# Scores ahead of the turned tile in TensorE's step of a first attention

**Profile.** The page is one execution under the profiler, slowest core; times in us unless marked ns, Lnnn a source line. Parts: engine busy times, 40 slices in busy tenths (PEclk is TensorE's granted clock), DMA queues, the critical chain, the costliest instruction groups (busy, mean ns, idle before and its releaser), DMA issues. The chain is left out here.

```text
span 880.8 us, 14779 instructions
## 1 busy us (share of the span) xinstructions
PE 734.8 (83%) x5026; PEld 346.4 (39%) x5026; DVE 760.4 (86%) x1493; ACT 668.3 (76%) x1418; POOL 179.5 (20%) x206
## 2 busy tenths in 40 slices
PE   6789989988887889632369999999989999999995
PEld 2333333333333333212233121111247666766664
DVE  5999999999999886477777999999658899899986
ACT  3898999899999635623156888888868878878884
POOL 0000000000000000000009617000024545545563
PEclk9799999899999899955579999999999999999998
DMA  4111111111131050170001001000000000000000
GB/s 161 46 63 37 36 53 56 37 36 41 68 91 57 1 155 1 38 251 0 1 12 61 2 1 37 28 11 1 2 1 2 2 1 15 1 2 13 1 14 13
DMA packets 34090, 31.92 MB, mean 36 GB/s; under 512 B 4896, under 2 KB 29728, under 8 KB 34016
## 3 DMA queue, kind: packets, MB, share of 16 engines
q1 hardware_dynamic: 33872, 30.85, 10.8%
q10 hardware_dynamic: 144, 0.13, 0.1%
HBM read 14.13 MB, written 1.05 MB: 17 GB/s over the span
## 5 line engine op out<-in xcount | busy, mean ns | idle before, releaser
L373 DVE TENSOR_REDUCE neg_max<-PS 128x2 f32<-128x1024 f32 x128 | 155.8, 1217 | 4.8 <-PE PS L231 4.7
L892 DVE TENSOR_REDUCE neg_max<-PS 128x2 f32<-128x1024 f32 x128 | 149.5, 1220 | 8.3 <-PE PS L687 7.0
L1809 POOL CAST exp_ring<-exp_ring 128x512 f16<-128x512 f32 x144 | 116.4, 809 | 188.0 <-ACT exp_ring L1788 187.6
L832 ACT ACTIVATE exp_ring<-PS 128x512 f32<-128x512 f32 x256 | 137.4, 601 | 18.5 <-PE PS L727 18.3
L1902 DVE TENSOR_TENSOR exp_ring<-exp_ring 128x512 f16<-128x512 f32 x144 | 105.1, 747 | 13.2 <-POOL exp_ring L1809 5.6
L1729 PE MATMUL PS<-w_high,exp_ring 128*128 128x128 f16 x576 | 103.9, 219 | 12.0 <-DVE exp_ring L1902 11.3
L1783 ACT ACTIVATE exp_ring<-PS 128x512 f32<-128x512 f32 x144 | 85.8, 596 | 32.7 <-PE PS L1717 28.1
L240 PE MATMUL PS<-ident,exp_ring 128*128 128x128 f32 x512 | 84.8, 290 | 25.1 <-ACT turned L315 24.6
L1732 PE MATMUL PS<-w_high,exp_ring 128*128 128x128 f16 x576 | 103.7, 219 | 0.0
L1731 PE MATMUL PS<-w_low,exp_ring 128*128 128x128 f16 x576 | 103.7, 219 | 0.0
L305 ACT ACTIVATE exp_ring<-PS,neg_max 128x512 f32<-128x512 f32 x128 | 90.8, 709 | 13.2 <-DVE neg_max L373 11.3
(11 more groups left out here) (305 smaller groups left out, 1330.3 us busy)
## 6 DMA issues: line engine op xcount, KB each, us to landing
q_stack<-qk_parts SPq DMA_DIRECT2D x57, 128.0 KB, 2.3
k_stack<-qk_parts SPq DMA_DIRECT2D x57, 128.0 KB, 2.3
qk_parts<-in_piwT SPq DMA_DIRECT2D x1, 2048.0 KB, 9.1
w_stage<-in_fcT SPq DMA_DIRECT2D x8, 256.0 KB, 4.6
w_stage<-in_prT SPq DMA_DIRECT2D x8, 256.0 KB, 4.0
x_transposed<-in_xT SPq DMA_DIRECT2D x4, 256.0 KB, 4.8
V<-in_patT SPq DMA_DIRECT2D x1, 512.0 KB, 4.9
spread<-in_spread SPq DMA_DIRECT2D x1, 512.0 KB, 5.7
```

What stands on the lines that cost most here:

```text
L373: nc.vector.tensor_reduce(M.nm0[:, n % 4, :], PS[:, bank:bank + 2, :], AX.X, ALU.max, negate=True)\
L832: nc.scalar.activation(M.Pr[:, n % RING, :], PS[:, 4 + n % 3, :], ACT.Exp, scale=A.scale).then_inc(exp_done, 1)
L892: nc.vector.tensor_reduce(cols, PS[:, bank:bank + 2, :], AX.X, ALU.max, negate=True).then_inc(freed, 1)
L1809: nc.gpsimd.tensor_copy(M.hh[n % A.Q], M.sq[n % A.SB]).then_inc(hi_done, 1)
```

**Starting point.**

| what | value |
| --- | --- |
| median of 3 runs | 884.88 us |
| the profiled execution's own time | 882.78 us |
| its span in the trace | 880.8 us |
| mean granted TensorE clock | 0.933 |
| busy over the span: VectorE, TensorE, ScalarE, GpSimd | 760.4, 734.8, 668.3, 179.5 us |
| first and last start of the take (L315) | 26.8 and 300.9 us |
| maxima (L373): 128 | 155.8 us, 1217 ns each, 4.8 us idle before them |
| joins (L390): 128 | 94.9 us, 742 ns each, no idle before them |
| takes (L315): 128 | 80.0 us, 625 ns each, 12.1 us idle before them |
| scores (L231): 256 matmuls | 81.3 us, 402 ns each, 14.1 us idle before them |
| turns (L240): 512 transposes | 84.8 us, 290 ns each, 25.1 us idle before them |

**Reference program.**

```python
dots = jnp.einsum('bhqd,bhkd->bhqk', q, k)          # 16 maps per sequence
attn_w = jax.nn.softmax(dots, axis=-1)
attn_w = attn_w.reshape(B, H, 2, T, T)
attn_w = attn_w[:, :, 0] - lam * attn_w[:, :, 1]    # two maps joined
attn = jnp.einsum('bhqk,bhkd->bhqd', attn_w, v)
...
```

**Change tried.** In each step of TensorE's loop the two score maps of step n+2 are issued first and the turn of the tile of step n-4 behind them. The waits inside `scores` and `turn`, the tiles, the banks and the other engines' programs stay the same. The two groups of matmuls trade places in TensorE's stream:

```diff
             for n in range(-A.LEAD, END + 8):
+                if n + A.LEAD < N:
+                    scores(n + A.LEAD)
                 if 0 <= n - A.TURN < N:
                     turn(n - A.TURN)
-                if n + A.LEAD < N:
-                    scores(n + A.LEAD)
                 piece = A.product(n)
                 if piece is not None:
                     product(*piece)
```

**After the run.** Slower: a run takes 4.3% more time than it did.

The changed kernel takes 928.87 us (median of 5 runs, 920.42 to 929.75); the kernel before, run beside it, takes 894.04 us (5 runs, 884.35 to 911.49). The ratio, which leaves out the run of 911.49 us as a slow one, is 1.0429, 95% interval 1.0382 to 1.0476: slower by about 4%. The profiled execution took 920.42 us, the fastest of the five; its span is 918.4 us, 37.6 us more than before.

What follows compares the result with a forecast made beforehand. VectorE bounds the first attention, ScalarE close behind, then ScalarE: 42 us of new stalls, less about 21.5 us of idle time, leave some 20, with 2 to 4 us given back; from 884 us to 902 us, 80% range 889 to 912.

Steps and rivals of the forecast that it cites:

- VectorE sets the pace, and earlier scores give back 2 to 4 us of its waits: First attention: VectorE, busy 49.57 of 50 us, sets the pace; its saved waits for scores give back 2 to 4 us.
- Behind a projection the scores wait for the exponentials of the same step, and ScalarE stalls in two steps for each projection: Steps behind projections: bank rotation makes scores wait for same-step exponentials; ScalarE stalls before the take, two steps per projection.
- 1.4 us each, 0.4 where a copy hides them, 42 us in all: ScalarE's stalls before takes: 14 query and key projections at 1.8 us, six value projections at 2.8, 42 us together.
- ScalarE's 21.5 us of idle time are used up, and some 20 remain: First attention: new stalls can use up ScalarE's 21.5 us of idle time; some 20 us remain as ScalarE sets the pace.
- The take comes behind the exponentials' end, the scores and the turn: 202.54 plus 0.60 plus 0.63: Step behind a projection: scores start at 202.54, then 0.60 and 0.63 us put the take at about 203.75, stalling ScalarE.
- VectorE never runs dry, and the time stays at 884 us: Strongest rival: ScalarE's slack lies just behind the stalls, VectorE runs a step or more behind; 884 us; no separate chance given.

**Why the prediction was wrong.**

The main cause of the measured outcome: in the steps behind a projection the scores wait for the exponentials of the same step, and the turn now waits behind the scores. That costs twice. ScalarE, which must take the turned tile before its next exponentials, stands still; and TensorE, with no turn to do meanwhile, stands idle too, its granted clock falls, and the steps that follow are slow. ScalarE stood idle 50.4 us before its takes, 12.1 before the change, and the time rose by a ratio of 1.0429. With the old order put back in just these steps, 40 of 128, the ratio was 1.0066; with the new order in just these 40 it was 1.0456.

The larger part goes through the clock. With TensorE's gap in step 4 of 13 groups filled by useless transposes the kernel took 903.03 us, ratio 1.0174: that is mostly the bare stall. The other 2.55% (1.0429 less 1.0174, 23 us of 886.6) went with the filling, as the granted clock of the first attention rose from 0.90 to 0.98. Before the change it was 0.96, so a part of these 23 us may be a gain over the kernel before and not loss undone. Behind such gaps scores and turns took nearly twice as long (1.03 and 1.09 us where they took 0.60).

- *VectorE sets the pace, and earlier scores give back 2 to 4 us of its waits.* It set the pace before, but nothing came back: its waits before the maxima rose from 4.8 to 17.5 us, 16.8 of them for the scores, which themselves stood behind ScalarE's exponentials.
- *Behind a projection the scores wait for the exponentials of the same step, and ScalarE stalls in two steps for each projection.* Right. In the trace of the changed kernel there is one such stall in step 4 of each of the 14 groups with a projection of queries and keys, a short one of 0.22 us in step 3 of 12 of them, and two in each of the six groups with a projection of values. ScalarE did not turn to its next exponentials meanwhile, though their maxima had been ready: in a stall that ended at 204.94 they had been done at 202.65. The Trainium skill, "TensorE: Matmul & The Clock Gate", section "Architectural detail: the array is 16× 32×32, not 1× 128×128", calls ScalarE's and VectorE's queues strictly first in, first out; the trace agrees, with 1.14 us idle ahead of that ready exponential.
- *1.4 us each, 0.4 where a copy hides them, 42 us in all.* Too high, but of the right kind. At the full clock a stall measured 1.14 and 0.22 us, and with the gap filled the stalls of these steps came to 32.7 us. The price was taken from the start of the old take (202.29), which overlaps the end of the exponentials; and it let the turn start 0.60 us behind the scores, where it starts 0.44 us behind them (203.86 and 204.30).
- *ScalarE's 21.5 us of idle time are used up, and some 20 remain.* With the gap filled ScalarE's idle time before exponentials, takes and copies was 0.3, 37.8 and 2.0 us, 40.1 together. That is 18.6 more than the 21.5 of before, and the kernel took 16.4 us more (903.03 against 886.6). The remainder came out, in part by luck: of the 40.1 us 32.7 are the new stalls, so some 14 of the 21.5 us were used up and not all, and the stalls, too, were smaller than forecast.
- *The take comes behind the exponentials' end, the scores and the turn: 202.54 plus 0.60 plus 0.63.* Here the prediction failed: it took these two durations, read at the full clock, for every step, and its sum had no term for TensorE's clock. The change itself opens a gap of 2.03 us ahead of the scores in step 4, where TensorE had turned a tile before, and the clock fell behind that gap in 11 of 14 groups, for 3.4 to 10.2 us each. There the same four transposes took 1.09 us and two score maps 1.03 us, and stalls grew from 1.14 to as much as 3.31 us. The missing term measured 2.55%, some 23 us. Without it the ratio was 1.0174, where the forecast of 902 us is 1.0194 of 884.88; with it the kernel took 928.87 us, above the range's upper end of 912 (and 884.88 us times the ratio is 922.8, still above it). The same page of the Trainium skill, section "HAM oscillation — how this bites in real kernels", tells of a matmul kernel whose recurring waits, there for transfers, let the clock fall each time, so that the work behind each wait starts slow. The trace agrees for most of these waits on ScalarE, with the clock at 0.52 from 205 to 211 us behind one of them, and 0.98 over the stage with one wait per group filled.
- *VectorE never runs dry, and the time stays at 884 us.* It ran dry: before its reciprocals, which wait for the exponentials, it was idle 18.1 us, 0.3 before.

**What to carry to other kernels.**

When two pieces of one engine's work trade places, look up for each step what the piece put first really waits for; an average wait hides the few steps where a rotation of buffers makes it wait for the current step, and there everything behind it in the same queue is late. Then ask what TensorE does during the new wait: if nothing, cost the steps behind it at the lower clock too; here that was the larger part of the loss (23 us, against some 16 for the stall itself). Work that is ready belongs in front of work that must wait, and here the turn that was ready had filled the gap.

**What was not expected.**

Adding 104 transposes (13 groups of eight) made the changed kernel faster by 26 us (928.87 to 903.03; by 2.55% when each is set against the kernel before beside it), in three of four runs; the fourth took 929.52 us, at a mean clock of 0.901 against 0.942 to 0.944. They cost nothing that shows, since they fit into a wait of about 2 us (1.09 us of transposes, 0.25 us of idle time left before the scores).
